# Rounding of the expert weight pieces moved to later steps of the attention turns

**Trace summary.** One profiled execution on the slowest core, in us unless ns is written; L12 is line 12 of the kernel. 1 busy time (PEld: TensorE's weight loads), 2 busy tenths in 40 slices (PEclk: granted clock), 3 DMA queues, 4 the chain that ended last, 5 costly groups with the idle time before them and its releaser, 6 DMA issues.

```text
span 2066.4 us, 46456 instructions
## 1 busy us (share of the span) xinstructions
PE 1770.2 (86%) x18226; PEld 1350.6 (65%) x18226; DVE 1289.7 (62%) x2595; ACT 702.4 (34%) x1295; POOL 898.8 (43%) x851
## 2 busy tenths in 40 slices
PE   2799889988998988998899873799999837999798
PEld 1577667766776666777677761577777624556587
DVE  8666776676766567676766674333377376336576
ACT  1333433333433443333343331344444311123122
POOL 4155645554553354556455552455455412112222
PEclk9889999998999999999999986899999956559599
DMA  7142424242422242424242409211111200000000
GB/s 189 32 103 61 113 54 113 61 113 60 107 61 56 61 113 54 113 61 113 54 113 62 108 32 372 63 56 51 59 58 40 61 26 0 1 1 2 31 11 31
DMA packets 67718, 148.44 MB, mean 72 GB/s; under 512 B 14779, under 2 KB 37619, under 8 KB 66996
## 3 DMA queue, kind: packets, MB, share of 16 engines
q1 hardware_dynamic: 63764, 135.20, 24.6%
q0 software_dynamic: 3744, 10.26, 1.3%
HBM read 57.85 MB, written 35.21 MB: 45 GB/s over the span
## 4 chain that ended last, share of the span: by engine, by line
PE 75%; DVE 13%; issue 4%; ACT 2%; DMA 2%; POOL 1%; SPq 1%; ACTq 0%; POOLq 0%; DVEq 0%
PE ps L1737 26%; PE ps L1835 12%; PE ps L1772 7%; PE ps L1815 7%; PE ps L2002 6%; PE ps L1816 6%; PE ps L2092 5%; PE ps L1770 2%; DMA QA<-Q_h 2%; DVE Y L418 1%; DVE AT L1224 1%; DVE latf L1286 1%; DVE wtmp L1277 1%; ACT PT L939 1%; DVE PR L1249 1%
## 5 line engine op out<-in xcount | busy, mean ns | idle before, releaser
L727 POOL TENSOR_TENSOR PR<-PT 128x512 f16<-128x512 f32 (+1 forms) x416 | 436.9, 1059 | 514.9 <-ACT PT L939 514.5
L939 ACT ACTIVATE PT<-ps 128x512 f32<-128x512 f32 (+1 forms) x576 | 328.8, 597 | 415.8 <-PE ps L1816 415.2
L1177 DVE TENSOR_REDUCE mxs<-ps 128x1 f32<-128x512 f32 x512 | 343.4, 688 | 116.8 <-PE ps L1772 106.3
L1835 PE MATMUL ps<-V_h,PT 128*128 128x65 f16 (+1 forms) x2304 | 345.7, 202 | 5.4 <-POOL PR L727 4.3
L1835 PE MATMUL ps<-V_l,PT 128*128 128x65 f16 (+1 forms) x2304 | 340.1, 200 | 0.0
L1835 PE MATMUL ps<-V_l,PR 128*128 128x65 f16 (+1 forms) x2304 | 338.2, 199 | 0.0
L1835 PE MATMUL ps<-V_h,PR 128*128 128x65 f16 (+1 forms) x2304 | 337.8, 199 | 0.0
L1815 PE MATMUL ps<-QA,KA 128*128 128x512 f32 (+1 forms) x576 | 262.9, 456 | 79.1 <-ACT PT L939 74.2
L1835 PEld LDWEIGHTS ps<-V_h,PT 128*128 128x128 bf16 (+1 forms) x2304 | 234.8, 102 | 119.1 <-issue 87.6
L1816 PE MATMUL ps<-QB,KB 65*128 65x512 f32 (+1 forms) x576 | 245.7, 427 | 0.0
L1835 PEld LDWEIGHTS ps<-V_l,PT 128*128 128x128 bf16 (+1 forms) x2304 | 236.7, 103 | 0.4
(11 more groups left out here) (356 smaller groups left out, 3812.6 us busy)
## 6 DMA issues: line engine op xcount, KB each, us to landing
QA<-Q_h SPq DMA_DIRECT2D x64, 256.0 KB, 4.7
latf<-wexp SPq DMA_DIRECT2D x32, 512.0 KB, 6.0
wsplit<-wst SPq DMA_DIRECT2D x32, 512.0 KB, 5.0
wx<-wsplit SPq DMA_DIRECT2D x8, 2048.0 KB
KA<-K_h SPq DMA_DIRECT2D x32, 275.5 KB, 3.1
KA<-K_l SPq DMA_DIRECT2D x32, 275.5 KB, 3.9
KB<-K_h SPq DMA_DIRECT2D x32, 275.5 KB, 5.5
QB<-Q_l SPq DMA_DIRECT2D x32, 256.0 KB, 6.2
```

What stands on the lines that cost most here:

```text
L727: nc.gpsimd.tensor_tensor(PR[0:m, s % RING, :], PT[0:m, s % RING, :], upper(s)[0:m], ALU.subtract).then_inc(s_rem_pool, 1)
L939: nc.scalar.activation(PT[0:m, s % RING, :], score_banks[s % 2][0:m], ACT.Exp, scale=HD ** -0.5).then_inc(s_exp, 1)
L1177: r = nc.vector.reduce_max(mxs[:, a, t:t + 1], max_banks[:, a * HALF:a * HALF + HALF], AX.X)
L1835: mm = nc.tensor.matmul(pv_bank[:, q, :], p, v, start=(kt == 0 and q == 0 and k == 0), stop=(kt == KT - 1 and k == 3), skip_group_check=True)
```

**Old kernel.**

| | us |
|---|---|
| median of 3 runs | 2072.67 |
| lowest and highest run | 2069.05, 2073.54 |
| the profiled execution's own time | 2068.15 |
| its span | 2066.4 |
| PE busy | 1770.2 (86%) |
| DVE, POOL, ACT busy | 1289.7, 898.8, 702.4 |
| mean TensorE clock granted | 0.89 of full |

**Reference program.**

```python
x = x + L0_xattn(ctx, layernorm(x))     # queries, keys, values: 16 heads of 64
x = x + L0_ffn(layernorm(x))            # 8 experts, top 2 of 8 per token
x = x + L1_xattn(layernorm(x), ctx)
x = x + L1_ffn(layernorm(x))            # 4 MLP experts and a causal convolution
```

**Modification.** The scaling of the second piece goes from DVE's step 31 to 30. ACT's rounding of the first piece goes from steps 18 and 19 to 22 and 23, POOL's remainders from 20 and 21 to 25 and 26. The rounding of the second piece goes from steps 33 and 34 to the next turn's steps 0 and 1, its remainders from 34 and 35 to the next turn's steps 3 and 4; in the last turn both halves come at step 35. SP's list is as it was, but its second `load_piece` of a turn now follows POOL's step 26 instead of 21, and the first one POOL's step 4 instead of the turn before's 35.

```diff
--- before.py
+++ after.py
@@ -520,9 +520,19 @@
         QK_AT, M0_AT, M0_MAX, M0_T = 10, 20, 28, 29
         WQK_AT, WO_SPLIT_AT = 7, 16
 
-        WMAX_AT, WSCALE_AT = {13: 0, 29: 1}, {15: 0, 31: 1}
-        WHI_AT = {18: (0, 0), 19: (0, 1), 33: (1, 0), 34: (1, 1)}
-        WLO_AT = {20: (0, 0), 21: (0, 1), 34: (1, 0), 35: (1, 1)}
+        WMAX_AT, WSCALE_AT = {13: 0, 29: 1}, {15: 0, 30: 1}
+        WHI_AT, WLO_AT = {22: 0, 23: 1}, {25: 0, 26: 1}
+        WHI_NEXT, WLO_NEXT = {0: 0, 1: 1}, {3: 0, 4: 1}
+
+        def piece_halves(at, at_next, g, s):
+
+            jobs = [(2 * g, at[s])] if s in at else []
+            if s in at_next and g > 0:
+                jobs.append((2 * g - 1, at_next[s]))
+            if s == STEPS - 1 and g == B * PAIRS - 1:
+                jobs += [(2 * g + 1, 0), (2 * g + 1, 1)]
+            return jobs
+
         PIECE = [divmod(k, PIECES) for k in range(E0 * PIECES)]
 
         SLOT0, OG_AT = SLOTS, {28: 0, 33: 1}
@@ -733,9 +743,8 @@
                     if s == WO_SPLIT_AT:
                         pool.wait_ge(s_job, jobs_before(b, i) + AWJOBS)
                         split(wo_raw, wo, s_wo_raw, g + b + 1, s_wo)
-                    if s in WLO_AT:
-                        i2, a = WLO_AT[s]
-                        k, cols = 2 * g + i2, slice(HALF * a, HALF * a + HALF)
+                    for k, a in piece_halves(WLO_AT, WLO_NEXT, g, s):
+                        cols = slice(HALF * a, HALF * a + HALF)
                         pool.wait_ge(s_wsh, 2 * k + a + 1)
                         nc.gpsimd.tensor_tensor(wst[:, 1, cols], latf[:, a, :], wst[:, 0, cols], ALU.subtract).then_inc(s_wsl, 1)
 
@@ -927,9 +936,8 @@
                     m = P if s % KT < TB else S
                     if g == 0 and s == 0:
                         act.wait_ge(s_pref, 16 * 2 * B)
-                    if s in WHI_AT:
-                        i2, a = WHI_AT[s]
-                        k, cols = 2 * g + i2, slice(HALF * a, HALF * a + HALF)
+                    for k, a in piece_halves(WHI_AT, WHI_NEXT, g, s):
+                        cols = slice(HALF * a, HALF * a + HALF)
                         act.wait_ge(s_wscale, k + 1)
                         if k >= 1:
                             act.wait_ge(s_wst, 16 * k)
```

**Effect.** Run time went down by 3.6%.

| us | before | after |
|---|---|---|
| median | 2070.86 (4 runs, 2067.30 to 2073.54) | 1996.15 (4 runs, 1992.00 to 1999.26) |
| profiled execution, its span | 2068.15, 2066.4 | 1999.26, 1997.5 |
| PE, DVE, POOL, ACT busy | 1770.2, 1289.7, 898.8, 702.4 | 1735.1, 1252.9, 872.4, 697.7 |
| mean granted clock | 0.89 | 0.91 |

The ratio is 0.9639, 95% interval 0.9614 to 0.9664: 74.7 us less. The prediction said 2025, range 1988 to 2048. So the sign and the range held, and the saving was forecast at 47 us, 28 too low; the range of the prediction's own case, 2012 to 2043, was missed by 16 us. Some executions, one each of e1, e3, e8 and e9, two of e6 and a few of the kernel before, came about 40 us shorter, and the only one of them that was traced (e6) had this behind the attention, with 110 us less at the lower clock; so small differences are read from the pieces of a turn and not from medians.

A forecast was written before the change was run, and what follows sets the result against it. PE was taken to be bound by stalls behind ACT's rounding, then by operand copies. A turn of 65.2 us instead of 68.2 saves 42 us over 14 turns, plus 4 and 1: 47 off 2072.67, so 2025, range 1988 to 2048.

The forecast's parts named there:

- the prediction's own case: Whole kernel, all main steps together: 47 us saved, 2025 us, range 2012 to 2043, 55% chance.
- The stall at the turn's end goes and nothing takes its place within the cover: M0 to next M1 copy: 2.69 us stall and its low clock go, 23.07 to 19.3 us, with 0.7 us cover.
- Moving the first piece gains nothing, since its stall lies inside the copies' wait: Before M0: the 1.93 us stall at ACT's step 18 goes, but PE then waits for the operand copies; gain nothing.
- M0 copy to M0 stays at 7.9: First M0 operand copy to first M0 matmul: the copies hold this piece at 7.9 us whatever PE does.
- The clock charge of 2.25 us: Behind M0: the 2.7 us idle before it brings the lower clock, costing 2.25 us a turn, bounds 0 and 3.4.
- M1 at 7.9 with 0.8 us idle: First M1 copy to M1: PE's own work takes 7.1 us, the copies hold it at 7.9, 0.8 us idle.
- Turns 7 and 15: The two turns outside the 14 ordinary ones: gains of 4 us in turn 7 and 1 us in turn 15.
- The load: Next piece's load before DVE's step 29 maximum: lands at 572.6 to 576.1, wanted at 575.37, at worst 0.7 us late.
- Rival 4: Late load delays DVE's step 29 maximum and step 32 `PR`: 15 us per us past cover, plus 34 for clock; 5%.
- rival 1: Clock holds before M0, so 15 times 2.25 us come back: 34 us more saved, 1991 us; 22%.
- Rival 2: Clock falls twice a turn, also after the 0.8 us idle before M1: 34 us less gain, 2059 us; 10%.
- Rival 3: Operand copies do not bind at M1 or M0: turn of 59.45 us, 132 us saved, 1941 us; 3%.

The follow-up runs named there:

- e1: Changed kernel with only the first piece's rounding moved, the second piece left as in the kernel before: 2066.31 us.
- e3: Changed kernel with ACT's rounding of the first piece back at steps 18 and 19, remainders still at 25 and 26: 2007.41 us.
- e8: e5 with ACT's rounding of the first piece back at steps 18 and 19: 2011.31 us.
- e9: e4 with one wait added, so that POOL's `PR` of step 0 follows DVE's of step 35: 1995.17 us.
- e6: Changed kernel with the edits of e4 and e5 together: 1954.71 us.
- e2: Changed kernel with only the second piece's rounding moved, the first piece's rounding and remainders back at 18 to 21: 2009.17 us.
- e0: The changed kernel run once more, unaltered, for comparison: 1994.66 us.
- e4: Changed kernel with the second piece's rounding at the next turn's steps 2 and 3, its remainders at 4 and 5: 2019.85 us.
- e7: Changed kernel with the first piece's remainders at steps 28 and 29 instead of 25 and 26, making the next load late: 2051.56 us.
- e5: Changed kernel with M0's two copies of `Q` issued earlier, ahead of the two of `K`: 1961.64 us.
- e10: Changed kernel with the edits of e5 and e9 together: 1953.73 us.

**Why the prediction was right, and where it was off.**

- **The stall at the turn's end goes and nothing takes its place within the cover.** Right. 19.24 us in turns without low clock, 19.3 predicted. e2 shows that this half is worth 61.6 of the 76.
- **Moving the first piece gains nothing, since its stall lies inside the copies' wait.** Right for its length while the copies bind: e3's turns without low clock, and e1 with 4.5 us. What e2 and e3 are slower than e0 by, 13 to 15 us, is not the stall's length. e8 shows the condition.
- **M0 copy to M0 stays at 7.9.** This step failed, by 0.68 us a turn, 9.5 us in all. I took 7.9 for what the copies take, from two turns; they take 7.1 to 7.2, and those two turns had an instruction packet 5.3 to 5.4 us behind the first copy. In the changed kernel no M0 had one of 16 KB, two M1 had. That the packet is the cause rests on the count under e3 alone. The store, which I named as a help of 0.1 us, has no part in it (e2 against e3). 7.1 us is also the least that the four copies took in any run; for the estimate of 4.4 us after the Trainium skill, "DMA: Bandwidth & Descriptors", section "Anatomy of one DMA", no run speaks.
- **The clock charge of 2.25 us.** Too large by 1.2 us a turn, 16.5 us, the largest error. The place was right, the size was taken from a stall of 2.69 us, which 3.4 or 6.8 us followed every time. The wait came out at 2.2 us (2.7 predicted, since the floor was lower), and over the six kernels that have it (changed, e0, e1, e4, e7, e9) the clock fell behind it in 69 of 84 turns, mostly for 3.4 us. One such fall costs 1.35 us (20.6 against 19.24), not half of 3.4.
- **M1 at 7.9 with 0.8 us idle.** The size was near, 8.08, and the mechanism wrong. PE is not held by copies there. Its own way takes 7.5 us (e9), not the 7.1 that I took from a stretch at half clock, and the rounding at step 0, behind a scaling that ends too late, adds the rest, as PE's timeline at the start of turn 6 shows:

```profile
486.43 0.50 PE L1823 MATMUL ps<-QA,KA 128*128 128x512 f32 x1 [0.68 <-ACT PT L947]
```

  I had seen this delay and put it inside an idle time that did not exist.
- **Turns 7 and 15**: 5.4 and 4.3 us for 4 and 1. In turn 15 the waits for POOL did grow, and the lost stall and its clock outweighed them.
- **The load**, 0.7 us late at the worst: it landed 3.5 to 4.1 us ahead of DVE's maximum. POOL's remainders took 1.16 us and not up to 1.60, as they no longer ran beside DVE's `PR`, and the load landed after 4.3 us and not 6.1; it no longer follows the copies for M0. Rival 4's price of a late load came out near, and not by its parts. By its own rule, with 1.95 us of wait in e7 and 0.7 and 0.8 us covered, it makes 15 x 0.45 + 34 = 41 us. Measured were 55 to 57 between the medians and 49 between the spans of e7 and e0, of which 36.5 are in the 14 turns; the cover of 0.8 us by the copies before M1 did not exist.
- **The rivals.** The time lies at rival 1's 1991, but its mechanism, a clock that holds, came true in 5 of 14 turns only. The other part was the copies' floor, so that the time agrees with it by chance, and it was the range's stretch to 1988 for this rival that took the result in. Rival 2 did not come: no low clock before M1 in 13 of 14 turns. Rival 3 did not either: PE waits for copies at M0 every time. Of the signs, PE's wait at M0 came as 2.2 us and not as 2.5 to 2.8, and the one of 0.6 to 1.0 at M1 in turn 8 alone.

The sum of the misses: 0.68 + 1.24 - 0.18 = 1.74 us a turn, 24.4 us over 14, and 4.7 in turns 7 and 15, less 7.1 lost ahead of and behind the attention, is 22.0: the 68.9 us between the spans against the 47 forecast. Between the medians it is 74.7, as the profiled execution lay 2.7 us below its median before and 3.1 above it after.

**What to carry to other kernels.**

A floor read from two turns may hold a rare disturbance; read the landings of all turns, and take the least that repeats. When a stall is removed, ask what it held back elsewhere: here an engine's wait kept two engines from subtracting side by side, and taking it away cost more than the wait. And price a stall with the clock behind it (here 1.35 us where 3.4 us of the lower level followed, 2.7 where it was 6.5), but from idle times of the same size: behind 2.2 us the clock fell in 69 of 84 turns, mostly for 3.4 us, behind 2.7 us in 15 of 15, for 4.5 in the mean.

**What the runs showed of the hardware that was not expected.**

- TensorE idle for 0.4 to 1.2 us before M0, in otherwise dense work, was followed by the lower clock in none of 42 turns (e5, e6, e10); 1.93 us in 42 of 56 (10 of 14 in each of before, e2 and e3, 12 of 14 in e8); 2.1 to 2.5 us in 69 of 84 (changed, e0, e1, e4, e7, e9).
- One 16 KB instruction packet at the wrong moment goes with the last landing of the four copies 0.5 to 0.9 us later (39 of 39); that it is the cause is not shown.
- VectorE's subtraction of two SBUF operands, 128x512, took 0.69 us alone and 1.52 us beside GpSimd's (e4), up to 1.65 beside GpSimd's remainders of the pieces (before). GpSimd's own took 1.04 us alone and 1.09 to 1.19 in e4, but 1.43 to 1.52 in 13 turns of the changed kernel, where VectorE's had begun 0.1 us before it and kept its 0.68 us. So in these cases the one that began first lost little and the other most.
